# Gated attention: heads taken in pairs, and one projection step in every unit of attention

## The chip, the cores and the metric

The kernel is one program on one core of a Trainium2 chip. Its time is the device time of one execution in microseconds (us). TensorE (PE in the profile) multiplies matrices, and PEld is its load of the weights that stay in the array; VectorE is DVE, ScalarE is ACT, GpSimd is POOL, and SyncE (SP) issues the DMAs. Each engine runs its own list of instructions in order, and they wait for each other by semaphores. SBUF is the on-chip memory, and PSUM holds eight banks of 2 KB per partition (512 f32 numbers), into which TensorE writes.

## The reference

Four layers in a row, each followed by a residual and a layer norm: causal attention, a gated attention, attention with a position bias, and a sparse expert layer, on x of 4 batches x 1024 tokens x 128. The change concerns the second only. With H = 8 heads, E = 5 experts per head, DH = 64:

```
ss = sigmoid(x @ Ws);  sd = sigmoid(x @ Wd)      # (b, t, H, E)
ms = topk_mask(ss, 3); md = topk_mask(sd, 3)
ss_g = ss * ms;        sd_g = sd * md
q5 = (x @ Wq).reshape(b, t, H, E, DH);  kv = (x @ Wkv).reshape(b, t, 2, H, E, DH)
q = sum over e of q5 * sd_g;  k, v = sums over e of k5 * ss_g and v5 * ss_g
attn = softmax(q @ k.T * DH ** -0.5);  out = attn @ v
y = sum over h, e of (out_h @ Wo)_e * md;  x = layernorm(x + y)
```

## The kernel before

The four layers are four stages, one after the other: `pair_stage` (s0, causal), `attention_stage` (s1, gated), `pair_stage` (s2, biased) and `expert_stage`. Between stages every engine meets the others. All orders are written out by hand, in code that names for every engine what it does in which step.

The stage s1 does each of its 4 batches in phases that don't overlap:

1. `gates` (L606, L610): x is transposed, the gate logits are computed, ScalarE takes the sigmoid (L801), and `top_experts` on VectorE finds the best 3 of 5 (L953 to L965).
2. `gated_projections` (L628): for each of 8 token tiles and 8 heads, three f32 matmuls of 320 columns (q, k and v of five experts) go into six banks in turn. VectorE multiplies each with its gates (L986) and sums q over the experts (L990); GpSimd sums k and v (L1101). 64 such head-tiles make a batch.
3. `first_head`: the operands of head 0 are transposed and cut in a high and a low part (L433, L702, L854), and the row maxima of its scores are found: 16 tiles of 128 x 512, each a matmul (L461) and a reduction on VectorE (L860), in two banks in turn.
4. `quads`: the attention of 8 heads, 8 key tiles each: two matmuls per half for the scores (L489, L492), the exponential (L746), the product with v (L514), the row sums on GpSimd (L1074). The next head's operands and maxima are worked in between. This is 256 steps of one head x 128 keys x 1024 queries in the whole stage.
5. `output_projection` and the layer norm: z is transposed (L645), spread to the experts by the mask (L1020) and summed over the heads (L1025) on VectorE, transposed (L1208), projected (L657), transposed back, and normalised.

s0 and s2 work in another way: two heads are a pair, whose matmuls stand in the two halves of the array, a pair is cut into units of 128 keys x 512 queries x 2 heads (16 in s2), and `Pairs.jobs` lists for each unit which other jobs (operands, maxima, outputs of the batch before) are done beside it. Their lines are L1491 (maxima), L1510 and L1515 (scores), L1535 (values), L1627 (exponential), L1762 (reciprocals), L1768 (normalise), L1873 (sums on GpSimd). Both are the same before and after.

Of the kernel before, what the change touches and what calls it, by code (L numbers as in the profile page):

```python
# [43 lines left out]
RS_STEP = 5  # L44
LN_SPREAD = [[], [1, 2], [3], [4], [5, 6], [], [7], []]
LAG = 2
RECIPS = 8


C_IDENT, C_ANTI, C_MASKM, C_MASKS, C_ONES = 0, 128, 256, 384, 512  # L50
C_NEGD, C_FAR, C_TOK = 576, 584, 648
C_NEGP, C_ROWSEL = 656, 664
C_END = 672
# [20 lines left out]


class Stage:


    def __init__(self, name, heads, causal, biased, gated, scale):
        self.name, self.H, self.scale = name, heads, scale  # L80
        self.causal, self.biased, self.gated = causal, biased, gated
        self.NP, self.NQ = heads // 2, heads // RING


        self.items = ["Q00", "Q01", "Q10", "Q11"] if gated else ["A0", "A1", "B0", "B1", "V0", "V1"]
        self.sums = NB if causal else NB - 1

        self.mx_steps = [2, 2, 2, 3, 3] if causal else [0, 3, 3, 3, 3, 3, 1] if biased else \
            [3, 3, 3, 3, 2, 2]
        self.mt_step = 7 if biased else 6  # L90

        self.item_steps, self.v_steps = ([0, 1, 2, 3], []) if gated else ([0, 1, 2, 3], [0, 1])
        self.mx = [(i, c) for i in range(NB) for c in range(2) if not causal or 4 * c <= i]

    def slots(self, r, first, last, wrap):

        out = [[] for _ in range(NB)]  # L100
        more = not last or wrap
        if r == 1 and last and wrap:
            for c in range(2):
                out[RS_STEP - 3 + c].append(("xt", c))
        if r < RING - 1 or more:
            n = 0
            for j, count in enumerate(self.mx_steps):
                out[j] += [("mx", n + k) for k in range(count)]
                n += count
            out[self.mt_step].append(("mt",))  # L110
        if r > 0 or not first:
            out[RS_STEP].append(("rs",))
            if r % 2 == 0:
                for k in range(RECIPS // 2):
                    out[RS_STEP + 1 + k // 2].append(("recip", k))
            else:
                first_pair = r == 1 and first
                for k in range(RECIPS // 2):
                    if not first_pair:
                        out[k // 2].append(("recip", RECIPS // 2 + k))  # L120
                if not first_pair:
                    out[2].append(("norm",))
        if r % 2 == 0 and (r < RING - 2 or more):
            for k, j in enumerate(self.item_steps):
                out[j].append(("item", k))
        if r % 2 == 1 and (r < RING - 2 or more):
            for k, j in enumerate(self.v_steps):
                out[j].append(("item", len(self.item_steps) + k))
        return out

    def hi_count(self, k):

        return 3 * k + 2 if self.gated else [2, 4, 6, 10][k]

    def hi_end(self, k):

        return 3 * k + 3 if self.gated else [2, 4, 8, 12][k]

    def lo_count(self, k, part):

        if self.gated:
            return 2 * k + 2
        return 2 * k + 2

    def sum_count(self, j):

        return max(j, 1) + (1 if self.causal else 0)
# [1051 lines left out]
def masked_transpose(nc, pe, b, i, gsum_done, gt_done, gt_full, sT, gsum, cst):  # L1199

    gsum_done.wait(pe, b, i + 1)
    if i >= 2:
        gt_done.wait(pe, b, i - 1)
# [1288 lines left out]
```

## Time and profile before

| | us |
|---|---|
| median of 3 runs | 5240.43 (5239.76 to 5244.74) |
| the profiled execution, its own time | 5237.61 |
| its span | 5235.9 |
| PE, DVE, POOL, ACT busy | 4325.1, 3841.1, 2876.7, 1751.9 |
| mean clock granted to TensorE | 0.904 of full |

The span is what the trace covers; some 2 us of the execution lie around it. Busy time is a mean over stages with different limits: in the page's 40 slices (of 131 us), the gated stage lies in slices 10 to 24, where PE's digits go up and down between 4 and 9 and the clock's digits with them, while the stages around it have 8s and 9s.

### The profile page before, as it was taken

Reading aid. Unit: us, or ns where it says so; the run is one execution under the profiler, and the core shown is the slowest. Engines: PE = TensorE matmul, PEld = TensorE weight load, DVE = VectorE, ACT = ScalarE, POOL = GpSimd, SP = SyncE. Lnnn points to the kernel's source line nnn. Section 1 sums busy time; section 2 is a strip of 40 time slices with the busy share of each in tenths; the row PEclk is TensorE's granted clock in tenths of the full one; section 3 lists DMA queues with packets and bytes.
Section 4 is the critical chain, followed back from the end, with each engine's and each line's share of the span. In section 5 each row is a group of like instructions: output and inputs, shape, how many; then the busy total and the mean of one; then the engine's idle time right before and its main releaser. Section 6 shows DMA issues by size and latency. Waiting matters only on the chain. (4 is left out here: it accounts for less than half of the span.)

```text
span 5235.9 us, 66803 instructions
## 1 busy us (share of the span) xinstructions
PE 4325.1 (83%) x21322; PEld 2179.8 (42%) x21322; DVE 3841.1 (73%) x5975; ACT 1751.9 (33%) x2253; POOL 2876.7 (55%) x2356
## 2 busy tenths in 40 slices
PE   6999999997789498767958882799999999999957
PEld 3554445443334244333424431344444444444426
DVE  4877777785767786787769664688788878878834
ACT  2443434343025104401520440244344434434420
POOL 2655556465567186546727660366566656656620
PEclk7999999999889698878979895799999999999976
DMA  1000000000100000000000002212121212112010
GB/s 27 1 1 9 1 9 1 1 5 5 44 0 1 13 0 1 1 13 1 1 0 8 1 1 50 40 25 37 25 45 25 37 33 32 29 25 41 16 55 19
DMA packets 78561, 88.67 MB, mean 17 GB/s; under 512 B 17233, under 2 KB 66705, under 8 KB 77873
## 3 DMA queue, kind: packets, MB, share of 16 engines
q1 hardware_dynamic: 78256, 84.80, 8.6%
q8 instruction: 169, 2.77, 0.2%
q14 instruction: 136, 1.11, 0.1%
HBM read 74.50 MB, written 10.26 MB: 16 GB/s over the span
## 5 line engine op out<-in xcount | busy, mean ns | idle before, releaser
L1873 POOL TENSOR_TENSOR s_psum_p<-s_psum_p,s_prob 128x1024 f32<-128x1024 f32 (+3 forms) x640 | 1352.5, 2113 | 417.7 <-ACT s_prob L1627 378.9
L1627 ACT ACTIVATE s_prob<-s_sT 128x1024 f32<-128x1024 f32 (+2 forms) x896 | 836.1, 933 | 969.7 <-DVE s_sT L1757 480.3
L1535 PE MATMUL s_pv<-s_prob,s_vp 128*64 128x512 f32 (+3 forms) x3584 | 888.9, 575 | 3.9 <-POOL s_prob L1858 3.0
L1873 POOL TENSOR_TENSOR s_psum_p<-s_prob 128x1024 f32<-128x1024 f32 (+1 forms) x128 | 286.9, 2241 | 603.7 <-ACT s_prob L1627 601.0
L1762 DVE RECIPROCAL s_recip<-s_recip 128x128 f32<-128x128 f32 x512 | 481.3, 942 | 100.1 <-ACT s_recip L1577 100.1
L1491 PE MATMUL s_mx<-s_bh,s_ah 64*128 64x512 f32 (+3 forms) x1792 | 390.5, 431 | 183.2 <-DVE s_bm L1698 84.2
L1708 DVE CUSTOM_DVE_ANT_0 s_mx<-s_mx,s_strip 128x512 f32<-128x512 f32 x640 | 429.5, 713 | 111.7 <-PE s_mx L1491 110.8
L1074 POOL TENSOR_TENSOR s_psum_p<-s_psum_p,s_prob 128x1024 f32<-128x1024 f32 x192 | 455.9, 2375 | 65.7 <-ACT s_prob L746 56.0
L860 DVE TENSOR_REDUCE s_bm<-s_mxp 128x4 f32<-128x512 f32 x512 | 342.0, 686 | 150.2 <-PE s_mxp L461 142.7
L628 PE MATMUL s_sT<-s_wproj,s_yT 128*128 x1024 | 372.9, 482 | 90.6 <-DVE s_z L986 57.5
L1510 PE MATMUL s_sT<-s_ah,s_bh 64*128 64x512 f32 (+3 forms) x1792 | 414.3, 459 | 19.1 <-ACT s_prob L1627 18.8
L1698 DVE TENSOR_REDUCE s_bm<-s_mx 128x8 f32<-128x1024 f32 (+3 forms) x384 | 362.5, 944 | 53.4 <-PE s_mx L1491 44.6
L1101 POOL TENSOR_TENSOR s_z<-s_z 128x256 f32<-128x256 f32 (+1 forms) x512 | 302.2, 590 | 126.6 <-DVE s_z L986 104.4
L746 ACT ACTIVATE s_prob<-s_sT 128x1024 f32<-128x1024 f32 x256 | 262.1, 1024 | 273.8 <-PE s_sT L492 255.5
L1491 PEld LDWEIGHTS s_mx<-s_bh,s_ah 64*128 64x128 f32 x1792 | 172.9, 189 | 412.9 <-DVE s_bm L1698 166.0
L1515 PE MATMUL s_sT<-s_mr,s_rowsel 64*128 64x512 f32 (+3 forms) x1792 | 339.3, 373 | 0.0
L1510 PE MATMUL s_sT<-s_al,s_bh 64*128 64x512 f32 (+3 forms) x1792 | 339.2, 374 | 0.0
L1510 PE MATMUL s_sT<-s_ah,s_bl 64*128 64x512 f32 (+3 forms) x1792 | 339.1, 374 | 0.0
L1510 PEld LDWEIGHTS s_sT<-s_ah,s_bh 64*128 64x128 f32 x1792 | 168.8, 185 | 397.7 <-issue 214.8
L1714 DVE TENSOR_REDUCE s_bm<-s_mx 128x2 f32<-128x1024 f32 x192 | 232.8, 1212 | 102.5 <-PE s_mx L1491 102.2
L628 PEld LDWEIGHTS s_sT<-s_wproj,s_yT 128*128 128x128 f32 x1024 | 174.3, 196 | 283.6 <-issue 258.9
L1535 PEld LDWEIGHTS s_pv<-s_prob,s_vp 128*64 128x64 f32 x3584 | 178.3, 135 | 256.1 <-issue 225.8
(211 smaller groups left out, 7795.5 us busy)
## 6 DMA issues: line engine op xcount, KB each, us to landing
s_strip<-bias_rows SPq DMA_DIRECT2D x256, 144.0 KB, 5.8
s_near<-bias_rows SPq DMA_DIRECT2D x256, 48.0 KB, 2.0
x<-s_x SPq DMA_DIRECT2D x8, 512.0 KB, 3.2
s_wproj<-in_L_ffn_Wkv_dram SPq DMA_DIRECT2D x2, 1280.0 KB, 9.4
s_x<-in_L_attn_x_dram SPq DMA_DIRECT2D x4, 512.0 KB, 4.1
s_xnew<-x SPq DMA_DIRECT2D x4, 512.0 KB, 4.2
s_xtok<-x SPq DMA_DIRECT2D x4, 512.0 KB, 5.2
x<-s_xnew SPq DMA_DIRECT2D x4, 512.0 KB, 3.5
```

Source lines behind the costliest of these rows:

```text
L628: mm(o, xT[:, i * P:(i + 1) * P], wproj[:, k, ds((hh * 2 + half) * GW, GW)], start=True, stop=True)\
L860: nc.vector.tensor_reduce(bm[:, r % 2, i, 4 * c:4 * c + nblk], mxp[:, n % 2, 0:nblk * P].rearrange("p (j n) -> p j n", n=P), X, ALU.max)\
L1074: nc.gpsimd.tensor_tensor(out[:, lo:T], src, p[:, lo:T], ALU.add)\
L1491: last = mm(mx[:, hd, 0:hi], ah[heads(hd), g % 3, i * P:(i + 1) * P], bh[heads(hd), g % 3, c * CH:c * CH + hi], start=True, stop=True)
L1510: mm(sT[:, k % 2, hd, lo:CH], key[heads(hd), r, keys], query[heads(hd), r, cols], start=n == 0, stop=False)
L1515: last = mm(sT[:, k % 2, hd, lo:CH], rowsel[heads(hd), j if st.biased else 0, :], mr[heads(hd), g % 2, cols], start=False, stop=True)
L1535: last = mm(pv[heads(hd), lo:CH], vp[:, g % 2, j, heads(hd)], prob[:, k % PR, hd, lo:CH], start=j == 0, stop=end)
L1627: nc.scalar.activation(prob[:, k % PR, :, lo:CH], sT[:, k % 2, :, lo:CH], ACT.Exp, scale=st.scale).then_inc(exp_done, 1)
L1698: nc.vector.tensor_reduce(bm[:, g % 2, :, i, 4 * c:4 * c + nblk], mx[:, :, 0:nblk * P].rearrange("p a (j n) -> p a j n", n=P), X, ALU.max)\
L1708: last = nc.vector.tensor_tensor_reduce(out=mx[:, hd, :], in0=mx[:, hd, :], in1=strip[:, g % 2, hd, first:first + CH], scale=1.0, scalar=N ...
L1762: nc.vector.reciprocal(cols, cols).then_inc(recip_done, 1)
L1873: nc.gpsimd.tensor_tensor(out[:, :, lo:CH], src, p[:, :, lo:CH], ALU.add)\
```

## The change

`attention_stage` and `Stage` are removed. `gated_stage` with `Gated`, a subclass of `Pairs`, takes their place, with `gated_weights` ahead of it. What it does:

- **Weights.** `gated_weights` loads Wq, Wk and Wv head by head in strips of 64 columns (256 bytes), in two rounds of four heads, cuts them in a high part (ScalarE) and a low part (VectorE), and stores both to DRAM. For each head of each pair, SyncE loads its 983 KB again (`weights`), one head ahead.
- **Pairs and units.** 16 pairs (4 per batch) of 16 units. In unit n of pair g stands projection step ("pj") n of pair g + 2: one token tile of one head. It is three matmuls of 512 columns into one bank and three of 448 into the other (high x high, low x high, high x low), in place of three f32 matmuls of 320.
- **Who reads them.** VectorE weighs and adds the first bank's shares (five instructions of 128 or 64 columns, each adding to the one before), ScalarE weighs those of the second bank (five activations with the gate as scale), and GpSimd adds up the parts (four instructions).
- **Banks.** The projection steps, the maxima of pair g + 1 (16 per pair, each 2 heads x 512 keys, spread 1, 2, 2, 2, 2, 2, 2, 2, 1 over units 5 to 13) and the transpose of the maxima (unit 14) all use the same two banks `mx`. Whatever comes next waits until the one before has been read.
- **Other jobs.** The output work of the batch before (transposes "zt", products, half of the head sum on GpSimd, the rest on VectorE, "gt", "y", "t"), the gates ("gx", "gl") and the expert selection ("top") of the next batch, and the layer norm stand in units of other batches. The phases of a batch are gone; what is left ahead of the first unit is: gates and selection of batch 0, 32 projection steps, operands and maxima of pair 0.
- Constants that only the old stage used are dropped.

```diff
-                            for k in range(3):
-                                at = (i * (H // 2) + hh) * 6 + half * 3 + k
-                                u_read.wait(pe, b, at + 1 - 6)
-                                mm(o, xT[:, i * P:(i + 1) * P],
-                                   wproj[:, k, ds((hh * 2 + half) * GW, GW)], start=True, stop=True)\
-                                    .then_inc(u_full.sem, 1)
+class Gated(Pairs):
+    def __init__(self, name, scale):
+        super().__init__(name, False, False, scale)
+        self.mx_steps = [0] * 5 + [1, 2, 2, 2, 2, 2, 2, 2, 1, 0, 0]
+        self.NP = HF // 2
+        self.GP = B * self.NP
+    def jobs(self, g):
+        b, p = divmod(g, self.NP)
+        out = [[] for _ in range(self.U)]
+        n = 0
+        if g + 1 < self.GP:
+            for u, count in enumerate(self.mx_steps):
+                out[u] += [("mx", g + 1, n + k) for k in range(count)]
+                n += count
+            out[self.mt_unit].append(("mt", g + 1))
+        if g + 2 < self.GP:
+            for n in range(2 * NB):
+                out[n].insert(min(1, len(out[n])) if n != 14 else 0, ("pj", g + 2, n))
+        out[10].append(("rs", 2 * g))
+        if g > 0:
+            out[2].append(("rs", 2 * g - 1))
+        if p < 2 and b > 0:
+            for i in range(NB):
+                at = 8 + 2 * i - self.U * p
+                if 0 <= at < self.U:
+                    out[at].append(("zt", b - 1, i))
+                for late, kind in ((1, "zh"), (3, "zr"), (3, "gt")):
+                    if 0 <= at + late < self.U:
+                        out[at + late].append((kind, b - 1, i))
...
+        if g + 1 < self.GP:
+            for k, u in enumerate((0, 1, 3, 4)):
+                out[u].append(("item", g + 1, k))
...
+            for k in range(TOPS):
+                out[8 + k].append(("top", b + 1, k))
...
+            def banks_free(bank):
+                kind, of, n = banks
+                if kind == "pj":
+                    pe.wait_ge(p_act if bank else p_dve, E0 * (2 * NB * of + n + 1))
+                elif kind == "mx":
+                    pe.wait_ge(mx_read, NMX * of + n + 1)
+                else:
+                    pe.wait_ge(rows_done, 2 * of + 2)
...
+            def project(g, n):
+                for bank, (cols, full) in enumerate(((slice(0, CH), px_full), (slice(CH, NW), py_full))):
+                    banks_free(bank)
+                    o = mx[:, bank, 0:cols.stop - cols.start]
+                    mm(o, xh[:, rows], wr[:, hd, 0, cols], start=True, stop=False)
+                    mm(o, xl[:, rows], wr[:, hd, 0, cols], start=False, stop=False)
+                    mm(o, xh[:, rows], wr[:, hd, 1, cols], start=False, stop=True).then_inc(full, 1)
+            def maxima(g, n):
+                for bank in range(2):
+                    banks_free(bank)
+                for hd in range(2):
+                    last = mm(mx[:, hd, :], ah[heads(hd), g % 2, i * P:(i + 1) * P],
+                              bh[heads(hd), g % 2, half(c)], start=True, stop=True)
...
+            for g, u, k, c, j, todo in units():
+                scores(g, u, k, c, j)
+                steps = [t for t in todo if t[0] in ("pj", "mx")]
+                for t in steps[:1]:
+                    (project if t[0] == "pj" else maxima)(t[1], t[2])
+                if k >= 2:
+                    values(k - 2)
+                for t in steps[1:2]:
+                    (project if t[0] == "pj" else maxima)(t[1], t[2])
+                odd_jobs = [t for t in todo if t[0] in GMISC]
+                for t in odd_jobs[:1]:
+                    misc_job(t)
+                for t in steps[2:]:
+                    (project if t[0] == "pj" else maxima)(t[1], t[2])
...
+            def project(g, n):                                       # ScalarE
+                for e in (3, 4):
+                    nc.scalar.activation(out[:, (3 * e - 6) * DH + DH:(3 * e - 6) * DH + 3 * DH],
+                                         mx[:, 1, (e - 3) * P:(e - 2) * P], ACT.Copy,
+                                         scale=scale(0, e)).then_inc(p_act, 1)
...
+            def project(g, n):                                       # VectorE
+                        if e == 0:
+                            ins = nc.vector.tensor_scalar(o, src, scale(s, 0), None, ALU.mult)
+                        else:
+                            dve.wait_ge(p_dve, E0 * m + n)
+                            ins = nc.vector.scalar_tensor_tensor(o, src, scale(s, e), o, ALU.mult, ALU.add)
```

Two places show how the instructions stand. TensorE, two steps of attention with maxima between them. Before, in the phase `quads` (one head; s_mxp are the two banks of the maxima, s_misc the operands):

```order
L489 MATMUL s_sT<-s_a,s_b 128x512
L492 MATMUL s_sT<-s_a,s_b 128x512
L73 REGISTER_ALU
L461 MATMUL s_mxp<-s_b,s_a 128x512
L489 MATMUL s_sT<-s_a,s_b 128x512
L492 MATMUL s_sT<-s_a,s_b 128x512
L73 REGISTER_ALU
L461 MATMUL s_mxp<-s_b,s_a 128x512
L514 MATMUL s_pv<-s_prob,s_v_tok 64x512 x2
```

Now, one unit with two maxima (L1180) and a projection step (L1165 to L1167) between them, all in s_mx:

```order
L1203 MATMUL s_sT<-s_ah,s_bh 128x512 x2
L1203 MATMUL s_sT<-s_al,s_bh 128x512 x2
L1203 MATMUL s_sT<-s_ah,s_bl 128x512 x2
L1208 MATMUL s_sT<-s_mr,s_rowsel 128x512 x2
L1180 MATMUL s_mx<-s_bh,s_ah 128x512 x2
L1220 MATMUL s_pv<-s_prob,s_vp 64x512 x2
L1165 MATMUL s_mx<-s_wr,s_xh 128x512
L1166 MATMUL s_mx<-s_wr,s_xl 128x512
L1167 MATMUL s_mx<-s_wr,s_xh 128x512
L1165 MATMUL s_mx<-s_wr,s_xh 128x448
L1166 MATMUL s_mx<-s_wr,s_xl 128x448
L1167 MATMUL s_mx<-s_wr,s_xh 128x448
```

The projection has moved from a phase of its own into the attention step, ahead of the unit's second maxima matmul, which follows it in the same banks. On VectorE, such a unit and the next one's first reduction, in the second pair of a batch, where the selection of the experts (L1479 to L1483) stands too:

```order
L1501 TENSOR_REDUCE s_bm<-s_mx 128x2
L1451 TENSOR_SCALAR s_part<-s_mx,s_gate 128x128
L1454 SCALAR_TENSOR_TENSOR s_part<-s_mx,s_gate,s_part 128x128 x2
L1451 TENSOR_SCALAR s_part<-s_mx,s_gate 128x64
L1454 SCALAR_TENSOR_TENSOR s_part<-s_mx,s_gate,s_part 128x64
L1501 TENSOR_REDUCE s_bm<-s_mx 128x2
L1479 TENSOR_TENSOR s_beats<-s_gate 128x128
L1482 TENSOR_TENSOR s_keep<-s_keep,s_beats 128x128
L1483 TENSOR_TENSOR s_keep<-s_keep,s_beats 128x128
```

Before, VectorE's reductions in attention (L860) stood alone or beside L854, and the selection stood ahead of the projections.

## Rows read from the trace of the kernel before

**Rows 1.** Windows of the gated stage: the whole, then three phases of batch 0.

```profile
core 0: us, PE busy (x) PEld busy (x) DVE busy (x) ACT busy (x) POOL busy (x), PEclk, DMA share, GB/s
1308.90:3218.70 1909.80, 1436.99 (x4912) 711.14 (x4912) 1411.40 (x2157) 490.60 (x632) 1078.16 (x1284) 0.84 0.02 6
1349.60:1486.00 136.40, 127.25 (x372) 62.99 (x372) 121.21 (x256) 0.00 (x0) 110.06 (x250) 0.98 0.00 0
1515.00:1713.00 198.00, 187.13 (x719) 87.74 (x718) 132.21 (x194) 106.05 (x131) 150.20 (x62) 0.97 0.00 1
1713.00:1808.60 95.60, 35.21 (x114) 21.20 (x112) 73.75 (x33) 9.31 (x15) 1.66 (x1) 0.56 0.01 4
```

**Rows 2.** Timeline of SP's issues: start, duration, engine, line, out<-in.

```profile
1323.67 0.39 SPq L1156 DMA_DIRECT2D s_xnew<-x  x1
3218.73 0.35 SPq L2012 DMA_DIRECT2D s_z<-in_L_attn_Wq_dram  x1
```

**Rows 3.** Timeline of s0 and s2, full clock: maxima read, three chained matmuls.

```profile
1221.26 1.22 DVE L1698 TENSOR_REDUCE s_bm<-s_mx 128x8 f32<-128x1024 f32 x1 [0.60 <-PE s_mx L1491]
4016.74 0.50 PE L1448 MATMUL s_misc<-s_xh,s_wab 128*128 128x512 f32 x1
4017.31 0.39 PE L1450 MATMUL s_misc<-s_xh,s_wab 128*128 128x512 f32 x1
```

**Rows 4.** The same at half clock, in s0's first pair.

```profile
69.21 1.23 DVE L1698 TENSOR_REDUCE s_bm<-s_mx 128x8 f32<-128x1024 f32 x1 [0.89 <-PE s_mx L1491]
59.66 0.80 PE L1448 MATMUL s_misc<-s_xh,s_wab 128*128 128x512 f32 x1 [0.79 <-DVE s_al L1674]
60.68 0.63 PE L1450 MATMUL s_misc<-s_xh,s_wab 128*128 128x512 f32 x1
```

**Rows 5.** Small instructions on a 128-column bank: ACT pair, DVE with two pointers.

```profile
5128.94 0.62 ACT L2248 ACTIVATE m_h<-m_logit,m_b 128x128 f32<-128x128 f32 x2 [46.30 <-PE m_logit L2199]
L2316 DVE TENSOR_SCALAR m_res<-m_big,m_b,m_val_p 128x128 f32<-128x128 f32 x16 | 5.2, 410 | 27.1 <-PE m_big L2213 27.1
```

**Rows 6.** Timeline of a unit of s2: scores, values, next unit; and POOL against DVE.

```profile
4007.22 0.50 PE L1510 MATMUL s_sT<-s_ah,s_bh 64*128 64x512 f32 x2
4008.35 1.08 PE L1535 MATMUL s_pv<-s_prob,s_vp 128*64 128x512 f32 x4
4009.36 0.50 PE L1510 MATMUL s_sT<-s_ah,s_bh 64*128 64x512 f32 x2
4006.71 2.37 POOL L1873 TENSOR_TENSOR s_psum_p<-s_psum_p,s_prob 128x1024 f32<-128x1024 f32 x1 [0.20 <-ACT s_prob L1627]
4006.91 2.21 DVE L1724 COPY s_m<-s_dcol 128x32 f32<-128x32 f32 x1
```

**Rows 7.** Groups of the gated stage, by line and form: busy, mean ns.

```profile
L1101 POOL TENSOR_TENSOR s_z<-s_z 128x256 f32<-128x256 f32 x256 | 185.2, 723 | 106.5 <-DVE s_z L986 104.4
L1101 POOL TENSOR_TENSOR s_v_tok<-s_z 128x64 f32 x256 | 81.4, 318 | 0.0
L1025 DVE TENSOR_REDUCE s_qk_tok<-s_qk_tok 128x320 f32<-128x2560 f32 x25 | 111.3, 4451 | 0.9
L1020 DVE TENSOR_TENSOR s_qk_tok<-s_mxp,s_keep_d 128x2560 f32<-128x2560 f32 x26 | 73.4, 2825 | 7.2 <-PE s_mxp L645 4.9
L893 DVE RECIPROCAL s_recip<-s_recip 128x128 f32<-128x128 f32 x128 | 108.2, 908 | 79.3 <-ACT s_recip L702 79.0
L957 DVE TENSOR_TENSOR s_psum_p<-s_psum_p 128x128 f32<-128x128 f32 x40 | 15.4, 386 | 1.4
```

**Rows 8.** Windows of s0 around a drop of the clock, and s2.

```profile
502.50:505.00 2.50, 1.10 (x12) 0.70 (x10) 2.12 (x3) 0.80 (x2) 1.75 (x3) 1.00 0.00 0
505.00:507.50 2.50, 2.50 (x11) 1.19 (x11) 2.33 (x3) 0.37 (x1) 0.01 (x1) 0.75 0.00 0
3400.00:4800.00 1400.00, 1309.47 (x7209) 613.29 (x7207) 1146.06 (x2004) 589.99 (x695) 888.57 (x370) 1.00 0.19 32
```

**Rows 9.** One line each: normalise in s0 and s2, over all its instructions (min/median/max).

```profile
L1768 DVE TENSOR_TENSOR s_z<-s_z,s_recip x128: 676/1632/2874, 118.3 to 5015.6; 128x512 f32<-128x512 f32 x128
```

More of the change, by code:

```diff
@@ L39 @@
 NE, TOPK = 16, 32
-RING = 4
 PR = 4
@@ L43 @@
 LN_STEPS = 7
[L44 to L53, printed above, removed]
+C_IDENT, C_MASKM, C_ONES = 0, 128, 256
+C_TOK, C_NEGP, C_ROWSEL = 320, 328, 336
+C_END = 344
 NPAIR = 8
@@ L61 @@
 NROW = P // ROWS
+RINGP = 3
+TOPS, TOPN, TOPC = 6, 2, 38
 class Tally:
@@ L73, in wait @@
         eng.wait_ge(self.sem, group * self.per + (count + self.credit))
[L76 to L147, printed above, removed]
@@ L1199, in masked_transpose @@
[L1199 to L1203, printed above, removed]
-    for k in range(3):
-        rows = P if k < 2 else DH
-        at = (i % 2) * CH + k * P
-        src = gsum[:, i, :, :].rearrange("p e d -> p (e d)")[:, k * P:k * P + rows]
-        last = nc.tensor.transpose(sT[0:rows, 1, at:at + P], src, cst.ident[:, :])
-    last.then_inc(gt_full.sem, 1)
 class Pairs:
@@ L1988, in bias_rows @@
     return tables
+class Gated(Pairs):
[27 more added lines that the diff above has]
+                        out[at + late].append((kind, b - 1, i))
+        if p == 1 and b > 0:
+            for at, job in ((2, ("y", b - 1, 0)), (4, ("t", b - 1, 0)),
+                            (11, ("y", b - 1, 1)), (13, ("t", b - 1, 1))):
+                out[at].insert(0, job)
+        if g + 1 < self.GP:
+            for k, u in enumerate((0, 1, 3, 4)):
+                out[u].append(("item", g + 1, k))
+        if p == 0 and b + 1 < B:
+            for u, job in ((5, ("gx", b + 1, 0)), (6, ("gx", b + 1, 1)),
+                           (7, ("gl", b + 1, 0)), (8, ("gl", b + 1, 1))):
+                out[u].append(job)
+        if p == 1 and b + 1 < B:
+            for k in range(2):
+                out[15].append(("xs", b + 1, k))
+            for k in range(TOPS):
+                out[8 + k].append(("top", b + 1, k))
+        for s, u in ((2 * g - 1, 3), (2 * g, 11)):
+            if s >= 0:
+                for n in range(4):
+                    out[u + n].append(("recip", s, n))
+                out[u + 4].append(("norm", s))
+        if p == 2 and b > 0:
+            for n in range(7):
+                out[1 + n].append(("ln", b - 1, n))
+        return out
@@ L2379, in constants @@
     cst.ones = raw[:, C_ONES:C_ONES + DH]
-    cst.negd = raw[0:NB, C_NEGD:C_NEGD + NB]
-    cst.far = raw[:, C_FAR:C_FAR + NB * NB].rearrange("p (i j) -> p i j", i=NB)
     cst.tok = raw[:, C_TOK:C_TOK + NB]
@@ L2418, in build @@
         half = HF * GW
-        used = attention_stage(nc, cst, Stage("s1", HF, False, False, True, DH ** -0.5),
-                               {"Wq": a["L0_ffn_Wq"], "Wk": a["L0_ffn_Wkv"][:, 0:half],
-                                "Wv": a["L0_ffn_Wkv"][:, half:], "Ws": a["L0_ffn_Ws"],
-                                "Wd": a["L0_ffn_Wd"], "Wo": a["L0_ffn_Wo"]}, x[1], x[2])
+        used = gated_stage(nc, cst, Gated("s1", DH ** -0.5),
+                           {"Wq": a["L0_ffn_Wq"], "Wk": a["L0_ffn_Wkv"][:, 0:half],
+                            "Wv": a["L0_ffn_Wkv"][:, half:], "Ws": a["L0_ffn_Ws"],
+                            "Wd": a["L0_ffn_Wd"], "Wo": a["L0_ffn_Wo"]}, x[1], x[2])
         cst.recycle(used)
```

1593 lines of the change are left out of this document (712 added, 881 removed).

## The prediction

> **What bounds the kernel now.** I read the page's slices first, then the windows of the gated stage by phase, then the timeline of single steps. The stages around the gated one keep TensorE at 93% (1309 of 1400 us) and VectorE at 82% at the full clock [rows 8]. The gated stage runs from its first instruction at 1308.9 to the next stage's first load at 3218.7, 1909.8 us, with PE busy 75%, DVE 74%, POOL 56% and ACT 26% at a mean clock of 0.84 [rows 1, 2]. The reader is to see that no engine bounds the whole: the projection phase is VectorE's (121 of 136 us), the attention phase TensorE's (187 of 198). Laying the phases over each other is worth something if the units then run as full as those of s2. So the question is what one unit costs.
>
> **The change, part by part.** All durations are those of the profiled execution (5237.6 us, 2.8 us under the median of the runs); I build the new stage up and compare it with 1909.8.
>
> *A unit with two maxima* (7 per pair). Count from the end of VectorE's first maxima reduction. TensorE then fills the first bank with three chained matmuls: 0.57 + 0.39 = 0.96 us at the full clock; the 0.60 before a maxima reduction, which holds a 0.50 matmul, leaves 0.05 on either side [rows 3], so VectorE starts at 1.07. Its five instructions: no row has this form. From below, a 128-column read of PSUM without a pointer is 0.28 (1.22 us at 1024 columns, 1.04 ns each off that); from above it is the 0.41 of the two-pointer one [rows 3, 5]. I take one pointer at the middle, 0.35 and 0.28 at 64 columns, 1.65 for the chain with its own waits (1.4 to 1.95): done at 2.7. The second bank is full at 1.63; a pair of activations on 128 columns from PSUM takes 0.62, so 0.36 and then 0.26 each [rows 5], 0.05 less at 64 columns: 1.25 for five, done at 2.95. The second maxima matmul waits for both banks. Then gap 0.6 and read 1.22 [rows 3], then the next unit's first maxima, again 0.6 + 1.22: the unit takes **6.6 us**. In it TensorE works 3.8 us: scores and values take 2.14 from unit to unit [rows 6], the projection 1.4, maxima 0.25. So what was two free engines becomes one chain TensorE, ScalarE, TensorE, VectorE, TensorE, VectorE, because nothing is double-buffered.
>
> The Trainium skill (ScalarE: Activation LUTs, "What ACT_TABLE_LOAD costs") gives an activation with a pointer operand 280 + 0.833 N ns, overlapping by 93; five would be 1.40 by it, 0.15 above my reading. The sum would be 17 us higher by the page.
>
> *A pair.* Seven such units 46.2; unit 5 with one maxima 4.8; from unit 13 through the transpose of the maxima to projection step 15, 7.5 (two chained steps and 1.3 for the rows). Six units without maxima: TensorE 2.14 + 1.4 + 0.85 for an operand or sum job = 4.4; POOL's 2.37 [rows 6] + 0.59, 0.32, 0.32, 0.45 by [rows 7] and dispatch, 4.3, is just under. With the way into unit 5 that is 28.2. Reciprocals and normalise that don't fit in the 0.6 gaps 2.5, one stall at unit 0 for POOL's last part 1. Sum **90 us**, 14 times: 1260. The last two pairs have no projection: 52 (maxima in chains of 3.66 a unit) and 39 (POOL's 2.4 a unit). Before, the same work per pair (1/4 of projections and attention) was (136 + 198) / 4 = 84 [rows 1]. So the steady units gain nothing by themselves.
>
> *Jobs of other batches*, three times: 8 products at 2.83 and 8 half sums at 4.45 / 2 are 40.5 us of VectorE [rows 7], in the chain but for some 8; the selection, 30 adds at 0.39 and more [rows 7], 22 less 3; layer norm and residual 13 less 5. Together **60 each, 180**. That is less than the output, layer norm, gates and first head of a batch before: 1910 / 4 = 477 less 334, so 143. Here lies the gain: 3 x 83.
>
> *Clock.* 3.8 us of work in 6.6 is 58%. In s0 a stretch of 2.5 us with PE busy 1.10 at the full clock is followed by 2.5 us at 0.75, with PE full [rows 8]. At half clock three chained matmuls take 1.65 in place of 0.96 and the maxima gap is 0.89 in place of 0.6 [rows 3, 4], so a unit is 1.8 longer. I take a quarter of the 98 + 7 units there: **47** (0 to 184).
>
> *Ahead of the first unit.* Weights, in two rounds one after the other: 24 issues in some 11 us (one takes 0.35 to 0.39 [rows 2], and some 0.1 lies between), some 14 until 256-byte rows land, cuts 5, stores 8, so 38 a round, **76** (50 to 110; nothing in the trace has such rows). Load, gates, selection: before, load to first projection was 1323.7 to 1349.6, 26, plus 2 for the cut of x. 32 projection steps with nothing beside them: at half clock 1.65 + 1.65 = 3.3 each, 106. Operands 10, 16 maxima at 2.1 (0.89 + 1.22 [rows 4]) 34, rows 2. Sum **256**. Before, the way to the first attention step was 206 (1308.9 to 1515).
>
> *After the last unit.* Sums, reciprocals 8; eight times product 2.83, POOL's half 3.0, rest 2.24 in series, 66; outputs, layer norm and store 31: **105**; before, this phase took 96 and a store [rows 1].
>
> Sum: 256 + 1260 + 52 + 39 + 180 + 47 + 105 = 1939, 29 more than 1910. So 5237.6 + 29 = 5267 for the own time and 5269 on the median. SyncE's 983 KB per head are hidden: 8 units, some 45 us, lie between two. The other stages stay as they are.
>
> **The rivals.**
>
> *The units run as full as s2's* (chance 0.25). If ScalarE and TensorE are ahead often enough, VectorE alone counts. Its work per pair is 16 x 1.65 + 16 x 1.22 + 8 x 0.91 of reciprocals [rows 7] + 7 for normalise, operands and rows = 60; sixteen pairs less the last two's missing steps (72) and with the jobs (73 each) are 1112 us. At s2's 82% [rows 8] that is 1356, the stage 256 + 1356 + 105 = 1717, and the time **5047**. For it: before, projections and attention got their bounding engine to 89% and 95% [rows 1]. Against: s2 has one maxima per unit with two banks to itself.
>
> *The clock stays at half in the maxima units* (0.12). 105 x 1.75 = 184 in place of 47: **5406**. For it: the output phase, with PE busy 37%, stood at 0.56 [rows 1]. Against: at half clock the same work is 7.6 of 8.4 us, and busy stretches got the clock back [rows 8].
>
> *VectorE waits for POOL's port* (0.10). A copy of 128x32 took 2.21 us, until POOL's addition ended [rows 6], and the two-input normalise took 0.68 to 2.87, median 1.63 [rows 9]. The projection reads PSUM and one SBUF tile and isn't of that kind. But the selection's 38 instructions and the layer norm now run beside POOL: at 1 us more each 38 x 3 = 114, half of it already taken: **5326**. The Trainium skill (GPSIMD Engine Reference, "Key points") names contention with instructions of two SBUF inputs or in a 2-port mode; by that rule the selection pays and the projection doesn't; the trace agrees for normalise and copy.
>
> *The change only moves the wait* (0.08): the gain of the rings is eaten exactly, **5240**.
>
> **How the numbers follow.** The serial walk has 0.45, with a range of its own of 5180 to 5345 from the bounds of VectorE's chain, the weights, and the jobs' hiding. What a measurement can tell from no change is 0.2%, 10 us. Of the walk's 0.45 I give 0.10 to faster, 0.04 to same and 0.31 to slower; the full units add 0.25 to faster; clock and port 0.22 to slower; the last rival splits 0.02, 0.02, 0.04. Together 0.37, 0.06, 0.57. The range for 8 in 10 must take in the faster case and most of the clock's: 5040 to 5400.
>
> **What would show it.** In the changed profile: VectorE's reductions in the maxima units each after a wait of 0.6 us or more for s_mx, units of 6.6 us there, and 4.4 elsewhere; the matmul behind the projection step waiting for ScalarE's s_part by 0.2 us rather than for VectorE's; PE's clock between 0.8 and 1 in the steady part; 250 us to the first unit; pairs of batches 1 to 3 with products some 30 us longer. Wrong if the pair takes 70 us or less (VectorE's sum), if five instructions of VectorE take 2.5 us, or if the stage's VectorE share is above 80%.

## The result, and the profile after

| kernel | median, us | runs | against before (95% interval) |
|---|---|---|---|
| before | 5240.1 | 4 | 1 |
| changed | 5271.7 (5267.4 to 5275.3) | 4 | 1.0059 (1.0043 to 1.0075) |

The changed kernel is 32 us, 0.6%, slower; 5269 was forecast. Its page shows where: in the gated stage PE's slices are more even than before (6 to 8 where they went between 4 and 9), but not fuller: TensorE is busy 70% of the stage (1359.6 of 1950.1 us) and was busy 75% [rows 1]. VectorE's slices are emptier (6s where s2 has 8s), 62% of the stage after 74%, and the clock is not at 9 throughout. First line: engines' busy time; then PE, DVE and the clock in 40 slices of 132 us, of which 10 to 24, counted from 0, are the stage.

```profile
PE 4247.9 (81%) x22330; PEld 2204.5 (42%) x22330; DVE 3632.3 (69%) x5893; ACT 1964.9 (37%) x3371; POOL 2852.1 (54%) x2356
PE   6999999997367786777687682699999999999957
DVE  4777777785356666766666653588788878878834
PEclk7999999998568998798799895799999999999976
```

The windows of the new stage, cut 1.7 us ahead of the first exponential of each pair (columns as in [rows 1]): all ahead of the first unit; then pairs 0, 1, 2, 3, 4, 5 and 7; then pairs 14 and 15, and the tail.

```profile
1309.10:1545.30 236.20, 106.29 (x267) 67.89 (x269) 95.32 (x232) 55.03 (x180) 51.58 (x128) 0.53 0.25 83
1545.30:1629.67 84.37, 70.86 (x357) 40.97 (x355) 51.64 (x107) 45.03 (x107) 55.46 (x74) 0.96 0.04 13
1629.67:1746.65 116.98, 85.61 (x349) 45.30 (x345) 79.36 (x153) 40.62 (x105) 60.50 (x79) 0.80 0.05 17
1746.65:1834.72 88.07, 69.83 (x349) 37.05 (x345) 57.62 (x116) 41.19 (x107) 59.53 (x79) 1.00 0.07 23
1834.72:1923.89 89.17, 73.33 (x349) 38.98 (x345) 57.04 (x114) 40.33 (x105) 59.16 (x79) 0.94 0.07 23
1923.89:2037.17 113.28, 85.36 (x400) 48.37 (x398) 75.14 (x123) 49.40 (x119) 69.91 (x84) 0.89 0.08 27
2037.17:2193.21 156.04, 103.45 (x396) 56.15 (x394) 105.41 (x163) 43.58 (x110) 73.33 (x81) 0.75 0.02 7
2286.73:2373.96 87.23, 71.21 (x349) 38.08 (x345) 56.72 (x114) 40.34 (x105) 59.18 (x79) 0.98 0.07 23
...
3060.90:3114.67 53.77, 44.75 (x253) 20.16 (x249) 39.94 (x44) 21.42 (x28) 36.18 (x19) 1.00 0.04 11
3114.67:3151.10 36.43, 36.43 (x206) 14.79 (x204) 10.17 (x11) 19.28 (x21) 32.92 (x15) 1.00 0.00 1
3151.10:3259.20 108.10, 32.30 (x89) 14.37 (x84) 52.99 (x30) 6.37 (x13) 28.81 (x11) 0.54 0.02 5
```

The stage took 1950.1 us against 1909.8 of before [rows 1]. A pair without jobs of other batches takes 87 us (pairs 0, 2, 3, 7, 11: 84.4, 88.1, 89.2, 87.2, 86.6), with VectorE busy 65% and TensorE 79% (pair 2): nobody is full. Pair 1 carries the selection of batch 1 and takes 117; pair 5 carries selection, products and outputs and takes 156, at a clock of 0.75.

One unit with two maxima in pair 3 (timeline, PE, ACT and DVE only), to be read beside [rows 3, 6]:

```profile
1872.06 0.35 DVE L1451 TENSOR_SCALAR s_part<-s_mx,s_gate 128x128 f32<-128x128 f32 x1 [1.13 <-PE s_mx L1167]
...
1873.17 0.72 ACT L1341 ACTIVATE s_part<-s_mx,s_gate 128x64 f32<-128x64 f32 x3
1873.42 0.28 DVE L1454 SCALAR_TENSOR_TENSOR s_part<-s_mx,s_gate,s_part 128x64 f32<-128x64 f32 x1
...
1874.04 0.51 PE L1180 MATMUL s_mx<-s_bh,s_ah 64*128 64x512 f32 x2 [1.48 <-ACT s_part L1341]
...
1874.58 1.23 DVE L1501 TENSOR_REDUCE s_bm<-s_mx 128x2 f32<-128x1024 f32 x1 [0.88 <-PE s_mx L1180]
...
1876.50 1.23 DVE L1501 TENSOR_REDUCE s_bm<-s_mx 128x2 f32<-128x1024 f32 x1
...
1877.87 0.47 PE L1165 MATMUL s_mx<-s_wr,s_xh 128*128 128x512 f32 x1 [0.40 <-DVE s_bm L1501]
...
1878.91 0.35 DVE L1451 TENSOR_SCALAR s_part<-s_mx,s_gate 128x128 f32<-128x128 f32 x1 [1.19 <-PE s_mx L1167]
```

From L1451 to L1451 are 6.85 us. VectorE waits 1.13 while the bank is filled with the projection, its five instructions end at 1873.70, ScalarE's at 1873.89; only then does TensorE, idle for 1.48, fill the banks with maxima, and VectorE has waited 0.88. That is the forecast walk in one piece.

### The profile page after: what moved, and what is told of

Its sections match the earlier page's. It is cut to its first block and busy times, and to the rows that moved or that the text cites. A ratio compares the mean times of both kernels' runs of the same rounds, so it can differ in the third digit from the quotient of the medians.

```text
span 5273.6 us, 62847 instructions
## 1 busy us (share of the span) xinstructions
PE 4247.9 (81%) x22330; PEld 2204.5 (42%) x22330; DVE 3632.3 (69%) x5893; ACT 1964.9 (37%) x3371; POOL 2852.1 (54%) x2356
## 3 DMA queue, kind: packets, MB, share of 16 engines
q8 instruction: 178, 2.92, 0.2%
## 5 line engine op out<-in xcount | busy, mean ns | idle before, releaser
L385 PE MATMUL s_mx<-s_bh,s_ah 64*128 64x512 f32 (+3 forms) x1792 | 390.1, 431 | 183.5 <-DVE s_bm L592 84.4
L1639 POOL TENSOR_TENSOR s_psum_p<-s_psum_p,s_prob 128x1024 f32<-128x1024 f32 x192 | 457.3, 2382 | 127.9 <-ACT s_prob L1350 125.1
L1647 POOL TENSOR_TENSOR s_part<-s_part 128x192 f32<-128x192 f32 x256 | 160.8, 628 | 602.4 <-ACT s_part L1341 602.4
L1501 DVE TENSOR_REDUCE s_bm<-s_mx 128x2 f32<-128x1024 f32 x256 | 311.0, 1215 | 172.5 <-PE s_mx L1180 170.8
L1165 PE MATMUL s_mx<-s_wr,s_xh 128*128 128x512 f32 (+1 forms) x512 | 254.0, 496 | 196.5 <-DVE s_bm L1501 150.3
L1337 ACT ACTIVATE s_part<-s_mx,s_gate 128x128 f32<-128x128 f32 x512 | 160.0, 363 | 611.9 <-PE s_mx L1167 589.8
L1451 DVE TENSOR_SCALAR s_part<-s_mx,s_gate 128x128 f32<-128x128 f32 (+1 forms) x512 | 159.8, 312 | 286.4 <-PE s_mx L1167 243.1
L608 DVE TENSOR_REDUCE s_bm<-s_mx 128x2 f32<-128x1024 f32 x192 | 232.5, 1211 | 102.5 <-PE s_mx L385 102.2
```

Source lines behind the costliest of these rows:

```text
L385: last = mm(mx[:, hd, 0:hi], ah[heads(hd), g % 3, i * P:(i + 1) * P], bh[heads(hd), g % 3, c * CH:c * CH + hi], start=True, stop=True)
L1501: nc.vector.tensor_reduce(bm[:, g % 2, :, i, c], mx[:, :, :], X, ALU.max).then_inc(mx_read, 1)
L1639: nc.gpsimd.tensor_tensor(out, src, p, ALU.add).then_inc(sum_done, 1)
```

## Experiments

All are edits of the changed kernel; "us" are medians, and the gain is against its 5271.7. The kernel before was timed again beside each group of runs (medians of 5235.2 to 5240.1), and the last column is against that.

| run | us | gain | against before (95% interval) |
|---|---|---|---|
| act4 | 5248.2 | 23.5 | 1.0015 (1.0006 to 1.0024) |
| notop | 5200.1 | 71.6 | 0.9924 (0.9910 to 0.9937) |
| split | 5152.8 | 118.9 | 0.9837 (0.9822 to 0.9853) |
| prologue | 5201.6 | 70.1 | 0.9924 (0.9909 to 0.9940) |
| topshift | 5228.8 | 42.9 | 0.9985 (0.9976 to 0.9994) |
| spread | 5221.7 | 50.0 | 0.9969 (0.9957 to 0.9981) |
| splitval | 5238.6 | 33.1 | 1.0002 (0.9993 to 1.0011) |
| splitearly | 5258.3 | 13.4 | 1.0033 (1.0021 to 1.0045) |
| splitmid | 5198.3 | 73.4 | 0.9926 (0.9910 to 0.9943) |
| combo | 5095.4 | 176.3 | 0.9733 (0.9720 to 0.9746) |
| combo2 | 5029.1 | 242.6 | 0.9597 (0.9581 to 0.9613) |
| combo3 | 4988.2 | 283.5 | 0.9525 (0.9512 to 0.9538) |

**Who ends last before the maxima (act4).**

```diff
                 for e in (2, 3, 4):
+                    if e == 4 and g >= 2:
+                        act.sem_inc(p_act, 1)
+                        continue
                     nc.scalar.activation(out[:, 3 * (e - 1) * DH:3 * (e - 1) * DH + DH],
```

> The changed kernel, in which ScalarE leaves out the last of its five activations in each projection step from pair 2 on (the fifth expert's q share is missing, and TensorE is told so 0.23 us earlier). Theory A (the maxima matmul behind a projection step waits for ScalarE, which ends after VectorE): 0.15 to 0.2 us less at the 8 or 9 places of a pair where maxima follow a projection, 14 pairs: 17 to 25 us less, 5250. Rival B (VectorE ends last, or something else holds the unit): 5268 to 5275.

23.5 us less, as theory A has it. The group of the maxima matmuls over the whole stage, in the changed kernel and then in act4 (busy, mean ns, idle before and releasers):

```profile
L1180 PE MATMUL s_mx<-s_bh,s_ah 64*128 64x512 f32 x512 | 145.9, 544 | 180.3 <-ACT s_part L1341 115.2 <-DVE s_bm L1501 65.0
```

```profile
L1180 PE MATMUL s_mx<-s_bh,s_ah 64*128 64x512 f32 x512 | 147.8, 551 | 156.3 <-DVE s_part L1457 71.7 <-DVE s_bm L1504 61.9 <-ACT s_part L1344 21.7
```

The wait put down to ScalarE passes to VectorE and is 24.0 us shorter in sum, and the whole is 23.5 us shorter: on this serial walk, the wait's length is its price.

**One bank filled while the other is read (split).**

```diff
+                for hd in range(2):
+                    banks_free(hd)
+                    mm(mx[:, hd, :], ah[heads(hd), g % 2, i * P:(i + 1) * P],
+                       bh[heads(hd), g % 2, half(c)], start=True, stop=True).then_inc(mx_full, 1)
...
+                for hd in range(2):
+                    dve.wait_ge(mx_full, 2 * (NMX * g + n) + hd + 1)
+                    nc.vector.tensor_reduce(bm[:, g % 2, hd, i, c:c + 1], mx[:, hd, :], X, ALU.max)\
+                        .then_inc(mx_read, 1)
```

> The changed kernel with each maxima step cut in two: one matmul, one semaphore count and one VectorE reduction of 512 columns for each of the two banks, so that one bank can be filled while the other is read. Theory A (the serial walk: TensorE and VectorE wait for each other because nothing is double-buffered): between the four reads of two adjacent maxima steps the 0.6 us of filling goes, against 0.16 us more reading a step (0.69 x 2 in place of 1.22); a unit with two maxima takes 5.3 to 5.7 us in place of the 6.8 measured, a pair without other jobs 77 in place of 88, the whole 5120 (5100 to 5160). Rival B (the units are held by an engine that is full, GpSimd or TensorE): only the added 0.16 x 256 us of VectorE show, 5275 to 5310.

119 us less: theory A, with a gain a fifth smaller than its 150. Rival B is out: more work for VectorE, and less time. The units are 6.1 us and not 5.5. The timeline of one, in pair 2:

```profile
1764.52 2.57 DVE L1500 TENSOR_REDUCE s_bm<-s_mx 128x1 f32<-128x512 f32 x4 [0.59 <-PE s_mx L1178]
...
1766.30 1.08 PE L1218 MATMUL s_pv<-s_prob,s_vp 128*64 128x512 f32 x4
...
1767.31 0.50 PE L1165 MATMUL s_mx<-s_wr,s_xh 128*128 128x512 f32 x1
...
1768.38 0.35 DVE L1449 TENSOR_SCALAR s_part<-s_mx,s_gate 128x128 f32<-128x128 f32 x1 [1.28 <-PE s_mx L1167]
```

Four reads stand in a row with no gap, and the 0.6 between them is gone. But TensorE reaches the projection only at 1767.31, after the values, although the first bank of the maxima is read by 1766.5 (the third of the four reads ends there), so VectorE still waits 1.28, as it waited 1.13 before. TensorE's own order now has a share in the chain.

**Two pairs of banks ahead of the first unit (prologue).** `two(at)` gives mx or the banks of sT, at = m % 2 for pairs 0 and 1, and each pair of banks has its own wait.

```diff
-                    banks_free(bank)
-                    o = mx[:, bank, 0:cols.stop - cols.start]
+                    banks_free(bank, at)
+                    o = two(at)[:, bank, 0:cols.stop - cols.start]
```

> The changed kernel, in which the 32 projection steps and 16 maxima ahead of the first unit alternate between the two banks mx and the two banks sT, which are idle there; everything from the first unit on is as it was. Theory A (the chain through one pair of banks sets the 3.4 us of a step): the step falls to what one engine needs, 1.75 (VectorE, GpSimd) at the full clock or 2.5 (six matmuls) at half clock, so the way to the first unit is 236 less 30 to 60 us: 5212 to 5242. Rival B (the step is TensorE's at half clock): within 10 us of 5272.

70 us less, 10 beyond the better end of A. The projection of pair 0 with operands, changed kernel and prologue (windows):

```profile
1393.47:1450.00 56.53, 42.58 (x94) 28.05 (x94) 23.50 (x76) 19.16 (x76) 25.27 (x64) 0.50 0.11 35
```

```profile
1390.67:1454.00 63.33, 53.64 (x198) 38.23 (x198) 47.19 (x156) 39.40 (x155) 46.12 (x118) 0.86 0.14 47
```

In some 60 us twice the matmuls are done, and the clock rises from 0.50 to 0.86. A step, from one first matmul to the next, is 3.45 us in the changed kernel (2.76 where the clock was full) and 1.54 here. The steps of prologue that still ran at half clock took 2.4 to 2.6. So both causes that the two theories had set against each other acted: the chain (2.76 against 1.54 at the full clock) and half the clock (3.45 against 2.76 with one pair of banks); and the clock rose once the chain was loosened, with the same work.

**The selection (notop, topshift).** notop leaves the duels of batches 1 to 3 out; topshift does them for all experts at distance n at once:

```diff
+                        high, low = slice(n, E0), slice(0, E0 - n)
+                        nc.vector.tensor_tensor(won, g5[:, :, low], g5[:, :, high], ALU.is_ge)\
...
+                        nc.vector.tensor_tensor(k5[:, :, high], k5[:, :, high], won, ALU.add)\
...
+                        nc.vector.tensor_tensor(k5[:, :, low], k5[:, :, low], won, ALU.subtract)\
```

> The changed kernel without the 30 duels of the selection for batches 1 to 3 (the masks of these batches stay at their first values); the other 8 instructions of a selection stay. Theory A (in the maxima units VectorE's work is all in the chain, and the duels, read from two SBUF tiles, also wait for the end of GpSimd's additions, and the units get longer and lose the clock): pair 1 of each batch falls from 117 to about 92 in batch 0, and as much in the next two: 70 to 85 us less, 5195. Rival B (only their own 0.386 us each, before, are in the chain): 30 x 0.39 x 3 = 35 less, 5237.

> The changed kernel, in which the selection compares expert e with e - s for all e at once, four comparisons, four additions and four subtractions of 128 to 512 columns in place of 30 of 128; same counts, same result, two of VectorE's units fewer. Theory A (each of the small instructions reads two SBUF tiles, and one that meets GpSimd's addition waits for its end; what counts is how many units hold one): the selection was worth 24 us a batch, 12 instructions in four units leave half of it: 30 to 40 us less, 5237. Rival B (only the bare durations count, 30 x 0.39 against 12 x 0.25 + 3840 x 1.04 ns): 3 x 4.6 = 14 less, 5258.

71.6 and 42.9 us less: both times theory A's side, the second 3 us beyond its 30 to 40. In the trace of the changed kernel (pair 5, timeline) the reason can be read:

```profile
2136.66 0.39 DVE L1482 TENSOR_TENSOR s_keep<-s_keep,s_beats 128x128 f32<-128x128 f32 x1
2136.75 2.44 POOL L1639 TENSOR_TENSOR s_psum_p<-s_psum_p,s_prob 128x1024 f32<-128x1024 f32 x1 [2.01 <-ACT s_prob L1350]
2136.96 2.47 DVE L1483 TENSOR_TENSOR s_keep<-s_keep,s_beats 128x128 f32<-128x128 f32 x1
2139.28 1.21 DVE L1501 TENSOR_REDUCE s_bm<-s_mx 128x2 f32<-128x1024 f32 x1
2140.54 0.51 PE L1165 MATMUL s_mx<-s_wr,s_xh 128*128 128x512 f32 x1 [2.52 <-DVE s_bm L1501]
```

An instruction of 0.38 us takes 2.47, until 0.24 after GpSimd's addition ends, and the maxima's reading and TensorE's projection behind it are late by those 2.1. Over all its calls in the stage L1483 has a mean of 750 ns with a minimum of 373; the same operation had 386 before [rows 7]. Of the 90 duel instructions of batches 1 to 3, 15 are stretched to 2.2 to 2.5 us; each of the 15 starts 0.04 to 0.40 us behind the start of an addition of L1639 and ends 0.24 to 0.25 behind its end. The 90 take 65.7 us of VectorE, where the 30 of batch 0, done with GpSimd idle, take 11.6, so 31 us are waiting; these 65.7 are nearly all of the 71.6 that notop gives back. In topshift the 36 take 31.2, with 6 stretched, 34.5 less of the 42.9. This is the mechanism of the prediction's third rival, at work in the selection. The Trainium skill (GPSIMD Engine Reference, "Key points") names it for instructions of two SBUF inputs, and the trace agrees. VectorE's projection instructions, one SBUF tile and PSUM, keep their 351 and 284 ns in the mean.

**Output jobs spread out (spread).** zt, gt, y and t are laid over three pairs by a table, the layer norm and SyncE's stores follow later.

```diff
+            for i, (zt, gt) in enumerate(((9, 12), (11, 15), (14, 21), (22, 25),
+                                          (24, 28), (30, 37), (38, 41), (40, 43))):
+                plan += [(zt, "zt", i), (zt + 1, "zh", i), (zt + 3, "zr", i), (gt, "gt", i)]
+            plan += [(27, "y", 0), (29, "t", 0), (44, "y", 1), (46, "t", 1)]
```

> The changed kernel with the output jobs of the batch before (zt, gt, y, t) laid over three pairs so that after unit 8 of a batch's first pair almost no unit holds two jobs of the one bank misc (before, units 0 to 4 of the second pair held two or three each); the layer norm goes from the third pair to the fourth. Same work. Theory A (TensorE stops at the second job of a unit until VectorE, which takes it up only in its next unit, has read the first; units 0 to 4 of the second pair are 47 us long in place of 21): 25 us less there, some 10 given back where the products now lie between maxima, three times: 5215 to 5240. Rival B (it is only the amount of VectorE's work, wherever it stands, that lengthens the pairs with output jobs): no gain, or 10 to 20 us more, since more products stand in maxima units: 5270 to 5290.

50.0 us less with the same work: theory A. This stop was not in the prediction at all. Unit 4 of pair 5 in the changed kernel, where t, zt and an item share the bank misc (timeline):

```profile
2075.80 0.38 PE L1148 MATMUL s_misc<-constants,s_yT 128*128 128x128 f32 x2
...
2078.96 0.64 DVE L1425 TENSOR_TENSOR s_x<-s_x,s_misc 128x512 f32<-128x512 f32 x1
...
2079.65 0.66 PE L1127 MATMUL s_misc<-constants,s_z 128*128 128x128 f32 x4 [3.48 <-DVE s_x L1425]
2080.34 2.82 DVE L1417 TENSOR_TENSOR s_prod<-s_misc,s_keep_d 128x2560 f32<-128x2560 f32 x1 [0.75 <-PE s_misc L1127]
2083.22 1.11 PE L1106 MATMUL s_misc<-constants,s_qk 128*128 128x128 f32 x4 [2.92 <-DVE s_prod L1417]
2084.27 0.79 PE L1203 MATMUL s_sT<-s_ah,s_bh 64*128 64x512 f32 x2
```

TensorE is idle for 3.48 + 2.92 us between three short jobs, because VectorE takes each job up only when its own list comes to it, behind other work, and the scores stand behind them. Units 0 to 4 of pair 5 were 47.5 us long (by the starts of the exponentials) and are 21.7 in spread. Pairs 4 to 7 together go from 450.1 (113.3, 156.0, 93.5, 87.2) to 430.3.

**Where the values stand (splitval, splitearly, splitmid).** After split TensorE's order counted, so I moved the values matmuls behind the projection:

```diff
-                if k >= 2:
-                    values(k - 2)
                 for t in steps[1:2]:
                     (project if t[0] == "pj" else maxima)(t[1], t[2])
+                if k >= 2:
+                    values(k - 2)
```

splitearly has the two lines ahead of `for t in steps[:1]` instead, and splitmid moves them only where a unit has three steps.

> The kernel of the run split, in which TensorE does the values matmuls of a unit behind its projection step in place of ahead of it where a maxima step comes first. Theory A (the unit is still one chain: values, 1.05 us, stand between a maxima's reading, of which only 0.7 us hide them, and the projection's filling; behind the projection ScalarE's reading hides them): a unit of 5.8 in place of 6.1 us, 8 in each of 14 pairs, 25 to 40 us less than split: 5113 to 5128. Rival B (GpSimd or TensorE hold the unit now): within 8 us of split, 5153.

> The kernel of the run split, in which TensorE does the values matmuls of a unit ahead of its first projection or maxima step (in split between the first and the second, in splitval behind the second). Theory A (what stands ahead of a wait is done while the wait runs; behind it TensorE sits idle and does it afterwards. splitval was 86 us slower than split because values lay behind two waits): in units where VectorE is late with other jobs, values ahead cost nothing and the projection comes 1 us sooner after the wait, up to 10 us less in a pair with jobs; in plain maxima units the bank is free 0.7 us before values end, 6.1 becomes 6.8. Together within 40 us of split either way, and at least 40 us faster than splitval: 5110 to 5195. Rival B (the values' place acts by delaying the release of prob or the row sums): then earlier values are faster everywhere, 5100 or less.

> The kernel of the run split, in which the values matmuls go behind the projection step only in the units that hold maxima, projection and maxima (units 6 to 12 of pairs 0 to 13); in splitval that was so in every unit with two steps, in units 5 and 13 and in pair 14 too. Theory A (values behind a wait cost where VectorE is late, that is in the middle units of the pairs with jobs of other batches, 10 to 15 us a pair there; pair 14 cost only 13 and units 5 and 13 1.8 a pair): 20 to 45 us under splitval, 5195 to 5220. Rival B (the loss of 86 lay in pair 14 and in units 5 and 13, and the middle units gain 1.5 a pair, as the first plain pair of splitval shows): some 20 under split, 5125 to 5145.

splitval missed: 86 us slower than split, where 25 to 40 less was expected. splitearly missed too: 105 us slower than split (the 0.7 in 8 units of 14 pairs is 78 already, which my own numbers had not added up), and its pairs 2, 3, 7 and 11 are 88.8 to 92.8. The order that stood there was the best of the three. splitmid decided between the two readings of splitval: 5198, where A said 5195 to 5220 and B 5125 to 5145. Its plain pairs 3, 7 and 11 gain a little (80.0, 79.9 and 79.9 against 80.7; pair 2 loses 2.9), pair 14 is 52.1 in place of splitval's 63.9, and pairs 1, 4, 5, 8, 9, 12 and 13 stay 5 to 8 longer than in split. Where the values stand behind two maxima, the loss can be read: pair 14 of splitval, timeline.

```profile
3059.54 2.56 DVE L1500 TENSOR_REDUCE s_bm<-s_mx 128x1 f32<-128x512 f32 x4
3060.27 1.10 PE L1178 MATMUL s_mx<-s_bh,s_ah 64*128 64x512 f32 x2 [1.17 <-DVE s_bm L1500]
3061.30 1.19 PE L1218 MATMUL s_pv<-s_prob,s_vp 128*64 128x512 f32 x4
...
3064.30 0.63 PE L1178 MATMUL s_mx<-s_bh,s_ah 64*128 64x512 f32 x2
...
3064.96 1.29 DVE L1500 TENSOR_REDUCE s_bm<-s_mx 128x1 f32<-128x512 f32 x2 [2.86 <-PE s_mx L1178]
```

TensorE waits 1.17 us with the values undone, then does them and the scores in one lump of 3.0 us, while VectorE has nothing to read for 2.86. The middle units of the pairs with jobs lose in the same way. In units 6 to 12 of pair 5, 71.1 us in split and 80.0 in splitmid, the wait of TensorE's projection (L1165) for VectorE's reading of the maxima grows from 18.1 to 29.5 us, and that of VectorE's maxima reading (L1500, L1503) for TensorE from 7.4 to 15.8 (groups of instructions in these units, split and then splitmid):

```profile
L1165 PE MATMUL s_mx<-s_wr,s_xh 128*128 128x512 f32 (+1 forms) x14 | 8.1, 577 | 18.1 <-DVE s_bm L1500 18.1
L1500 DVE TENSOR_REDUCE s_bm<-s_mx 128x1 f32<-128x512 f32 x28 | 18.1, 679 | 7.5 <-PE s_mx L1178 7.4
```

```profile
L1165 PE MATMUL s_mx<-s_wr,s_xh 128*128 128x512 f32 (+1 forms) x14 | 8.5, 610 | 29.5 <-DVE s_bm L1503 29.5
L1503 DVE TENSOR_REDUCE s_bm<-s_mx 128x1 f32<-128x512 f32 x28 | 17.9, 675 | 15.8 <-PE s_mx L1178 15.8
```

Why splitearly's pairs with jobs (153.7 for pair 5) gained nothing from the earlier values stays open.

**Together (combo, combo2, combo3).** combo is split, prologue, topshift, spread and the values of splitval; combo2 leaves the last out; combo3 moves the pieces of the selection as well:

```diff
-            for k in range(TOPS):
-                out[8 + k].append(("top", b + 1, k))
+        if p < 2 and b + 1 < B:
+            for k in range(TOPS):
+                if (13 + k) // self.U == p:
+                    out[(13 + k) % self.U].append(("top", b + 1, k))
```

> All together: maxima split by bank, two pairs of banks ahead of the first unit, the selection in 12 wider instructions, output jobs spread, values behind the projection. If the savings are of different places of one serial walk (theory A) they add up: 5272 less 119, 60, 35, 45 and 30: 4983, some 5 per cent under the kernel before. If an engine that is full takes over (rival B; VectorE's and TensorE's work per pair is 60 and 70 us of 88, TensorE's 70 x 14 pairs bounds the steady part): not below 5060.

> The kernel of the run combo with the values matmuls where the changed kernel has them: maxima split by bank, two pairs of banks ahead of the first unit, the selection in 12 wider instructions, output jobs spread. Theory A (savings at different places of one serial walk add up; the moved values took back what they took in splitval, 86 us): 5272 less 119, 70, 50 and 43 is 4990, and 5095 less 86 is 5009: 4985 to 5020. Rival B (a full engine takes over): 5060 to 5095.

> The kernel of the run combo2, in which the six pieces of the selection stand in units 13 to 15 of a batch's first pair and 0 to 2 of its second (units with one maxima step or none) in place of 8 to 13 of the second. Theory A (in the units without maxima VectorE has 1 to 2 us free, so what stands there is partly hidden): the pair with the selection is 10 us over the others in place of some 20, 15 to 35 us less than combo2: 4960 to 4985. Rival B (each piece meets GpSimd's addition and costs the same anywhere): within 8 us of combo2.

combo missed by 112 us: 30 were a gain expected of the values' new place, 66 are what that place cost (combo less combo2), and 16 are left. By its time alone, 5095, combo would have spoken for the full engine of rival B (not below 5060); combo2, which takes only the values' place back, rules that out. combo2 came to 5029, 9 us above the theory's range and 31 below the rival's: the four gains are 281.9 taken alone and 242.6 together, so 39 are lost. combo3 is 41 us faster than combo2, more than the 15 to 35 of A, though still 3 above its 4960 to 4985: in units without maxima VectorE's extra work is partly hidden, and of the 36 instructions of the selection 6 and not 11 are stretched beside GpSimd (25.7 us in sum and not 39.1). With 4988.2 it beats both kernels, before by 4.75% (4.6 to 4.9). Its pair 5, with half of the selection's pieces and three products (the changed kernel's has the whole selection and four):

```profile
1896.22:1994.50 98.28, 84.64 (x376) 46.95 (x374) 79.33 (x144) 41.81 (x106) 67.92 (x79) 0.89 0.03 11
```

It takes 98 in place of 156 us, and TensorE and VectorE are 86% and 81% busy; pairs 4 to 7, over which the same output jobs are spread, take 382.9 together in place of 450.1. Its way to the first unit is 160 in place of 236. So the changed kernel's layout can win; what it lacked was a second buffer at the places where two engines took turns, and a better place for the small jobs.

## Why the prediction was right

5269 was forecast, 5271.7 measured; the forecast mechanism, a serial walk of TensorE, ScalarE and VectorE through one pair of banks, is shown by act4, split and prologue. But the sum came out to 11 us by terms that erred both ways, and that closeness is luck: two terms were 20 and 41 us too high, one 69 too low. The 2.7 us between forecast and median are luck once more: the profiled execution is the slowest of the four (5275.3), and the rest of the kernel is 2.6 us shorter in it than before.

| term | forecast | measured |
|---|---|---|
| ahead of the first unit | 256 | 236.2 |
| 14 pairs without other jobs | 1260 (90 each) | 1219.4 (87.1 each) |
| jobs of other batches + clock | 180 + 47 | 296.2 |
| pairs 14, 15, tail | 52, 39, 105 | 53.8, 36.4, 108.1 |
| stage | 1939 | 1950.1 |

- **Unit with two maxima**: 6.6 forecast, 6.8 measured; without maxima 4.4, and 4.3. VectorE's five instructions took 1.64 (1872.06 to 1873.70), forecast 1.65; ScalarE ended 0.2 later, as forecast, and act4 shows that it counts. Its five activations take 1.23 by the wall (1872.66 to 1873.89): my 1.25 was right and the estimate of 1.40 worked out from the Trainium skill (ScalarE: Activation LUTs, "What ACT_TABLE_LOAD costs") too long.
- **Ahead of the first unit**: the weights took 53.7 (1309.1 to 1362.8) where I had 76, within 50 to 110; the 14 us until short rows land, which no run had shown, were part of that. A step was 3.45 at half clock (3.3), the 16 maxima 2.2 each (2.1). No term for a way around half the clock was in the sum, and prologue shows that one exists.
- **Jobs of other batches**: the mis-sized term. Over 87.1 us the pairs are longer by 30 (1), 26 (4), 69 (5), 6 (6), and so on: 296 in all, 69 more than jobs and clock had. Two things were missing. The selection costs 24 a batch (notop, 71.6 / 3) in its 30 duels alone, where I had 22 less 3 for all of it: the wait for GpSimd, which I had put into the third rival at 0.10, took place for the selection, with 31 us in sum and not the 114 of that rival. And the stops at the bank misc, in no step and no rival of mine, took 50 (spread).
- **Clock**: I took a quarter of the maxima units in all pairs. In the plain pairs it stays at 0.94 to 1.00; the loss lies in the pairs with jobs (0.80 in pair 1, 0.75 in pairs 5 and 9). From the mean clocks and spans of the 14 pairs, some 360 us were at half clock; at 12 us a unit there (the mean of units 6 to 12 of pair 5 is 11.6) and 1.75 each that is about 50, my 47. That price is worked out, no run took it alone. The sign given ahead, 0.8 to 1, did not hold for pairs 5 and 9, and these pairs were 69 and 70 us longer where 30 had been named.
- **The full units (5047, 0.25)**: VectorE is 65% busy in a plain pair and not 82%; nothing is ahead of anything there. combo3's 4988 is under that number only by its shorter way to the first unit: from the first exponential to the last, its 16 pairs take 1389 us, where the rival had 1356 and the changed kernel has 1603. So the rival named nearly what the layout can do, and not what this order of it does.
- **The clock at half throughout (5406)** is refuted by the plain pairs; **only moves the wait (5240)** is out by the interval.

## What to carry to other kernels

In this kernel, laying two phases over each other could gain only what their waits left free. Where both go through the same banks, write down the walk of one unit, with each fill and each reading, and compare it with the sum of the two phases. Then give the shared banks one counter each instead of one for both (119 us here), use banks that are idle in a prologue (70), and never put a second short job on a one-bank resource in a unit whose reader comes a unit later (50). When TensorE stands at a wait, what is behind it in its list is late by that wait, so a small job's place is found by a run and not by the sum of one plain unit.

## What was new in the hardware's behaviour

- A 128x128 operation of VectorE on two SBUF tiles that starts behind the start of GpSimd's 128x1024 addition takes 2.47 us in place of 0.38, to just after the addition's end, 15 times out of 15 in the changed kernel. The one that begins 0.09 us before the addition keeps its 0.39.
- TensorE's granted clock rose where waits were taken out, with the same work: 0.50 in the projection ahead of the first unit with PE busy 42.6 of 56.5 us, 0.86 in the mean in the same place with two pairs of banks, PE busy 53.6 of 63.3. At half clock a projection step took 3.45 us, at the full clock 2.76; with two pairs of banks 2.4 to 2.6 and 1.54.
- A VectorE reduction of PSUM costs little more in two pieces: 2.57 us for four of 512 columns in a row, where two of 1024 are 2.46.
